# Second-layer attention: the last key in one pass, and the router products moved to the last tiles' steps

**Trace summary.** The page is one execution under the profiler, slowest core; times in us unless marked ns, Lnnn a source line. Parts: engine busy times, 40 slices in busy tenths (PEclk is TensorE's granted clock), DMA queues, the critical chain, the costliest instruction groups (busy, mean ns, idle before and its releaser), DMA issues. The chain is left out here.

```text
span 1886.6 us, 39015 instructions
## 1 busy us (share of the span) xinstructions
PE 1739.7 (92%) x15084; PEld 1356.7 (72%) x15085; DVE 955.5 (51%) x1534; ACT 641.3 (34%) x1342; POOL 519.6 (28%) x400
## 2 busy tenths in 40 slices
PE   6999999999977999589999977985999999999996
PEld 5777777777755878478888843654888888888885
DVE  2444444444435776447457215756353774738800
ACT  2333333333323111135555423322333333333332
POOL 1111111111102110036555522101343443434432
PEclk9999999999987999689999978985999999999998
DMA  7311111111003000257567629605443673646512
GB/s 252 95 46 34 45 33 33 45 45 45 0 2 127 9 20 15 71 165 196 143 163 196 200 65 399 241 22 182 121 120 105 198 197 100 194 122 194 161 23 61
DMA packets 113771, 211.50 MB, mean 112 GB/s; under 512 B 8872, under 2 KB 29992, under 8 KB 113648
## 3 DMA queue, kind: packets, MB, share of 16 engines
q1 hardware_dynamic: 103376, 186.08, 30.4%
q0 software_dynamic: 10304, 24.12, 7.3%
HBM read 188.87 MB, written 23.40 MB: 113 GB/s over the span
## 5 line engine op out<-in xcount | busy, mean ns | idle before, releaser
L1475 POOL TENSOR_TENSOR x_hl<-rows,x_hh 128x512 fp32r<-128x512 f32 x138 | 192.2, 1392 | 264.3 <-ACT x_hh L1518 263.5
L1611 PE MATMUL x_YP<-x_w2l,x_hh 128*128 128x512 f32 x552 | 228.8, 414 | 1.7 <-DVE x_w2l L1423 0.9
L1581 PE MATMUL x_HP<-x_w1l,x_xh 128*128 128x512 f32 x552 | 222.4, 403 | 1.6 <-ACT x_xh L1493 1.6
L1582 PE MATMUL x_HP<-x_w1h,x_xh 128*128 128x512 f32 x552 | 218.2, 395 | 0.0
L1612 PE MATMUL x_YP<-x_w2h,x_hh 128*128 128x512 f32 x552 | 216.8, 393 | 0.0
L1421 DVE CAST x_w1h<-x_stage 128x1024 fp32r<-128x1024 f32 x88 | 98.8, 1123 | 224.7 <-PE x_HP L1586 221.7
L1503 ACT ACTIVATE rows<-x_HP 128x512 f32<-128x512 f32 x138 | 82.8, 600 | 373.3 <-PE x_HP L1586 372.5
L298 POOL TENSOR_TENSOR c_ctxl<-c_raw,c_ctxh 128x1024 fp32r<-128x1024 f32 x30 | 71.2, 2376 | 386.0 <-ACT c_ctxh L454 386.0
L1586 PE MATMUL x_HP<-x_w1h,x_xl 128*128 128x512 f32 x552 | 149.4, 393 | 0.0
L1615 PE MATMUL x_YP<-x_w2h,x_hl 128*128 128x512 f32 x552 | 148.5, 391 | 0.0
L476 ACT ACTIVATE c_sm<-c_sm,c_nmax 128x257 f32<-128x257 f32 x128 | 64.1, 503 | 207.4 <-DVE c_nmax L405 207.4
(11 more groups left out here) (340 smaller groups left out, 3291.2 us busy)
## 6 DMA issues: line engine op xcount, KB each, us to landing
x_stage<-in_w SPq DMA_DIRECT2D x192, 512.0 KB, 4.3
l_ctxT<-in_ctxT SPq DMA_DIRECT2D x32, 516.0 KB, 11.3
c_raw<-in_ctxT SPq DMA_DIRECT2D x32, 512.0 KB, 4.1
l_ctxn<-in_ctx SPq DMA_DIRECT2D x32, 512.0 KB, 9.0
c_maskt<-in_mask SPq DMA_DIRECT2D x8, 514.0 KB, 4.6
rows_out<-rows SPq DMA_DIRECT2D x16, 256.0 KB, 2.0
sums<-x SPq DMA_DIRECT2D x2, 2048.0 KB, 12.9
x<-in_x SPq DMA_DIRECT2D x1, 2048.0 KB, 13.5
```

What stands on the lines that cost most here:

```text
L1475: pool.tensor_tensor(hl[:, 4 * c:4 * c + 4, :].rearrange("p k n -> p (k n)"), g[c % 2], hh[:, 4 * c:4 * c + 4, :].rearrange("p k n -> p (k ...
L1581: pe.matmul(HP[:, c % 2, :], xh[:, k, :], w1l[:, k, cols], start=(k == 0), stop=False)
L1582: pe.matmul(HP[:, c % 2, :], xh[:, k, :], w1h[:, k, cols], start=False, stop=False)
L1611: pe.matmul(YP[:, 0, :], hh[:, k, :], w2l[:, k, :], start=(k == 0), stop=False)
```

**Timings so far.**

| | before |
|---|---|
| median of 3 runs | 1885.5 us (1882.01 to 1887.22) |
| profiled execution | 1888.42 us, span 1886.6 us |
| TensorE (PE) busy | 1739.7 us, 92% |
| VectorE (DVE) busy | 955.5 us, 51% |
| ScalarE (ACT) busy | 641.3 us, 34% |
| GpSimd (POOL) busy | 519.6 us, 28% |
| granted TensorE clock, mean | 0.946 of full speed |
| the same, 1210 to 1250 us / 1270 to 1290 us | 0.91 / 0.50 |

**Computes.**

```python
B, S, D, SK = 32, 32, 512, 257
# second layer, cross term: a linear attention, softmax over the features
n = layernorm(x)
w = einsum('bqd,bkd->bqk', n, ctx) * D ** -0.5          # 257 keys
x = x + softmax(einsum('bqk,bkd->bqd', w, ctx), axis=-1)
# second layer, self-attention: two query heads, one key and value head of 128
n = layernorm(x)
q, k, v = rope(n @ Wq), rope(n @ Wk), n @ Wv
x = x + softmax(causal(q @ k.T * 128 ** -0.5)) @ v @ Wo.T
# second layer, mixture: 8 experts, 2 per token
probs = softmax(layernorm(x) @ router_w.T)
x = x + sum_over_top2(probs, gelu(n @ w1[e]) @ w2[e])
```

**Modification.** The last key's scores are split into a high part, a low part and the high part again (96 columns in place of 32), and the last context rows into high, high and low, so that one f32r matmul over 96 rows takes the place of the f32 one. The context rows are loaded three times and split once. The row transposes (ROWST) and logits (LG) leave the loop's periods; the loop ends after period 7, and a written-out tail runs the last steps of tiles 6 and 7 with the rows and logits of all eight tiles between them. In the loop the output product (WO) comes before the head scores (SC).

```diff
-        self.ctxl = sb("ctxl", [B, D])
+        self.ctxl = sb("ctxl", [3 * B, D])
...
-        ls, lsl, lT = sb("ls", [P, SK]), sb("lsl", [P, 32]), sb("lT", [P, 3, P])
+        ls, lT = sb("ls", [P, SK]), sb("lT", [P, 2, P])
+
+        last_high, last_parts, lsl = sb("last_high", [P, 1], F32R), sb("last_parts", [P, 3]), sb("lsl", [P, 3 * B])
+        lastT, ctxl3 = sb("lastT", [3 * B, P], F32R), sb("ctxl3", [3 * B, D], F32R)
...
-        BANK = {"LS": 0, "XT1": 1, "PTT": 2, "LT": 3, "XT0": 4, "QKV": 6, "ROWST": 5, "PV": 2, "LO": 7, "OT": 1,
-                "RT": 3, "LG": 5, "SC": 4, "WO": 6}
-        ORDER = (("LS", 0), ("XT1", 1), ("PTT", 2), ("LT", 0), ("XT0", -1), ("QKV", 1), ("ROWST", 3), ("PV", 2), ("LO", 0),
-                 ("OT", 2), ("RT", 1), ("LG", 3), ("SC", 1), ("WO", 2))
-        PERIODS = range(-1, T + 3)
+        BANK = {"LS": 0, "XT1": 1, "PTT": 2, "LT": 3, "XT0": 4, "QKV": 6, "PV": 2, "LO": 7, "OT": 1,
+                "RT": 3, "SC": 4, "WO": 6}
+        ORDER = (("LS", 0), ("XT1", 1), ("PTT", 2), ("LT", 0), ("XT0", -1), ("QKV", 1), ("PV", 2), ("LO", 0),
+                 ("OT", 2), ("RT", 1), ("WO", 2), ("SC", 1))
+
+        TAIL = (("XT1", 7), ("PTT", 6), ("ROWST", 0), ("QKV", 7), ("LG", 0), ("PV", 6), ("ROWST", 1), ("OT", 6), ("LG", 1),
+                ("RT", 7), ("ROWST", 2), ("WO", 6), ("LG", 2), ("SC", 7), ("ROWST", 3), ("LG", 3), ("PTT", 7), ("ROWST", 4),
+                ("PV", 7), ("LG", 4), ("OT", 7), ("ROWST", 5), ("LG", 5), ("WO", 7), ("ROWST", 6), ("LG", 6), ("ROWST", 7), ("LG", 7))
+        PERIODS = range(-1, T)
...
                 if j == 0:
+                    pool.drain()
+                    pool.wait_ge(w_high, 1)
+                    pool.tensor_tensor(ctxl3[2 * B:, :], ctxl[2 * B:, :], ctxl3[2 * B:, :].bitcast(F32), ALU.subtract).then_inc(last_split, 1)
+                    pool.drain()
...
             def last_score(t):
                 wait_read(dve, "LS", t)
-                dve.tensor_scalar(lsl[:], tab("eye_tile").rearrange("p (t n) -> p t n", n=32)[:, t, :], ls[:, SK - 1:SK], None, ALU.mult)\
-                   .then_inc(lsl_ready, 1)
+                dve.tensor_copy(last_high[:], ls[:, SK - 1:SK])
+                dve.drain()
+                for i in (0, 2):
+                    dve.tensor_copy(last_parts[:, i:i + 1], last_high[:].bitcast(F32))
+                dve.tensor_tensor(last_parts[:, 1:2], ls[:, SK - 1:SK], last_high[:].bitcast(F32), ALU.subtract)
+                dve.drain()
+                dve.tensor_tensor(lsl[:].rearrange("p (i n) -> p i n", i=3),
+                                  tab("eye_tile").rearrange("p (t n) -> p t n", n=B)[:, t:t + 1, :].to_broadcast([P, 3, B]),
+                                  last_parts[:].unsqueeze(2).to_broadcast([P, 3, B]), ALU.mult).then_inc(lsl_ready, 1)
...
+            add_output(5)
+            low_x(7)
+            normed(2, 5, core.rows[:, 5, :])
+            rotate(7)
+            logits(0)
+            heads(6)
+            low_o(6)
+            logits(1)
+            add_output(6)
+            logits(2)
+            softmax(7)
+            normed(2, 6, core.rows[:, 6, :])
+            logits(3)
+            heads(7)
+            logits(4)
+            low_o(7)
+            logits(5)
+            add_output(7)
+            logits(6)
+            normed(2, 7, core.rows[:, 7, :])
+            logits(7)
...
-                act.activation(lT[0:32, 2, :], bank("LT", t)[0:32, 2 * P:3 * P], ACT.Copy)
-                act.activation(flat(lT[:, 0:2, :]), bank("LT", t)[:, 0:2 * P], ACT.Copy).then_inc(free[place["LT", t][0]], 1)
+                act.activation(lastT[:], bank("LT", t)[0:3 * B, 2 * P:3 * P], ACT.Copy)
+                act.activation(flat(lT[:]), bank("LT", t)[:, 0:2 * P], ACT.Copy).then_inc(free[place["LT", t][0]], 1)
...
-                pe.matmul(bank("LO", t), lT[0:32, 2, :], ctxl[:], start=True, stop=True, skip_group_check=True)
+                pe.matmul(bank("LO", t), lastT[:], ctxl3[:], start=True, stop=True, skip_group_check=True)
...
-                if is_tile(j - 3):
-                    rows_T(j - 3)
                 if is_tile(j - 2):
                     sums(j - 2)
...
                     rotated_T(j - 1)
-                if is_tile(j - 3):
-                    logits(j - 3)
+                if is_tile(j - 2):
+                    out(j - 2)
                 if is_tile(j - 1):
                     head_scores(j - 1)
-                if is_tile(j - 2):
-                    out(j - 2)
+            x_T(1, 7)
+            exps_T(6)
+            rows_T(0)
+            qkv(7)
+            logits(0)
+            sums(6)
+            rows_T(1)
+            heads_T(6)
+            logits(1)
+            rotated_T(7)
+            rows_T(2)
+            out(6)
+            logits(2)
+            head_scores(7)
+            rows_T(3)
+            logits(3)
+            exps_T(7)
+            rows_T(4)
+            sums(7)
+            logits(4)
+            heads_T(7)
+            rows_T(5)
+            logits(5)
+            out(7)
+            rows_T(6)
+            logits(6)
+            rows_T(7)
+            logits(7)
```

More of the change, by code:

```diff
@@ L1650, in load @@
             sp.dma_start(t[:], self.A[a].rearrange("(k p) n -> p k n", p=P)).then_inc(self.weights_in, 16)
-        sp.dma_start(self.ctxl[:], self.A["ctx"].rearrange("b k d -> b (k d)")[:, (SK - 1) * D:SK * D]).then_inc(self.weights_in, 16)
+        for i in range(3):
+            sp.dma_start(self.ctxl[B * i:B * i + B, :], self.A["ctx"].rearrange("b k d -> b (k d)")[:, (SK - 1) * D:SK * D])\
+              .then_inc(self.weights_in, 16)
         for j in range(2):
@@ L1693, in phase_layer1 @@
         weights_in = inputs.weights_in
-        WEIGHTS = 16 * 4
+        WEIGHTS = 16 * 6
         ctxT_in, ctxn_in = [sem(f"ctxT_in{t}") for t in range(T)], [sem(f"ctxn_in{t}") for t in range(T)]
@@ L1701, in phase_layer1 @@
         lshift, lexp = sem("lshift"), sem("lexp")
-        w_high, w_low, xh_ready, oh_ready = (sem(a) for a in ("w_high", "w_low", "xh_ready", "oh_ready"))
-        BANK = {"LS": 0, "XT1": 1, "PTT": 2, "LT": 3, "XT0": 4, "QKV": 6, "ROWST": 5, "PV": 2, "LO": 7, "OT": 1,
-                "RT": 3, "LG": 5, "SC": 4, "WO": 6}
-        ORDER = (("LS", 0), ("XT1", 1), ("PTT", 2), ("LT", 0), ("XT0", -1), ("QKV", 1), ("ROWST", 3), ("PV", 2), ("LO", 0),
-                 ("OT", 2), ("RT", 1), ("LG", 3), ("SC", 1), ("WO", 2))
-        PERIODS = range(-1, T + 3)
-        place, counts = {}, [0] * 8
[L1711 to L1715, removed]
+        w_high, w_low, xh_ready, oh_ready, last_split = (sem(a) for a in ("w_high", "w_low", "xh_ready", "oh_ready", "last_split"))
+        BANK = {"LS": 0, "XT1": 1, "PTT": 2, "LT": 3, "XT0": 4, "QKV": 6, "PV": 2, "LO": 7, "OT": 1,
[6 more added lines that the diff above has]
+        PERIODS = range(-1, T)
+        place, counts = {}, [0] * 8
+        uses = [(name, j - lag) for j in PERIODS for name, lag in ORDER if 0 <= j - lag < T]
+        for name, t in uses + list(TAIL):
+            b = (5, 0)[t % 2] if name in ("ROWST", "LG") else BANK[name]
+            counts[b] += 1
+            place[name, t] = (b, counts[b])
         def bank(name, t):
@@ L1768, in _ @@
                 if j == 0:
+                    pool.drain()
+                    pool.wait_ge(w_high, 1)
+                    pool.tensor_tensor(ctxl3[2 * B:, :], ctxl[2 * B:, :], ctxl3[2 * B:, :].bitcast(F32), ALU.subtract).then_inc(last_split, 1)
+                    pool.drain()
                     for i, (low, raw, high) in enumerate(((wqkvl, wqkv, wqkvh), (wol, wo, woh))):
-                        pool.wait_ge(w_high, i + 1)
+                        pool.wait_ge(w_high, i + 2)
                         pool.tensor_tensor(low[:], raw[:], high[:].bitcast(F32), ALU.subtract).then_inc(w_low, 1)
@@ L1777, in _ @@
                     rsqrt(1, j)
+            for t in (5, 6, 7):
+                rsqrt(2, t)
         @block.vector
@@ L1943, in _ @@
                     act.wait_ge(weights_in, WEIGHTS)
+                    act.activation(ctxl3[:], ctxl[:], ACT.Copy).then_inc(w_high, 1)
                     act.activation(flat(wqkvh[:]), flat(wqkv[:]), ACT.Copy).then_inc(w_high, 1)
                     act.activation(flat(woh[:]), flat(wo[:]), ACT.Copy).then_inc(w_high, 1)
-                if is_tile(j - 3):
-                    copy("ROWST", j - 3, flat(rowsT[:]), D)
                 if is_tile(j):
@@ L1954, in _, with rows_T @@
                     exps(j - 1)
+            def rows_T(t):
+                copy("ROWST", t, flat(rowsT[:]), D)
+            high("XT1", 7, flat(xh[:]), D, xh_ready)
+            copy("PTT", 6, flat(pT[:]), 2 * P)
+            rows_T(0)
+            rows_T(1)
+            high("OT", 6, flat(oh[:]), 2 * P, oh_ready)
+            copy("RT", 7, flat(rT[:]), W3)
+            rows_T(2)
+            rows_T(3)
+            exps(7)
+            copy("PTT", 7, flat(pT[:]), 2 * P)
+            rows_T(4)
```

(10 more changed lines are left out.)

**Predicted.** Each loop period of some 16 us was taken to close on a chain from feature product through VectorE's softmax and variance to the last output products; its terms gave about nothing, the end 2 to 3 us gained: 1883 us, range 1876 to 1889.

**After the run.** About level: a run takes 0.45% more time than it did.

The changed kernel took 1894.18 us (median of 6 runs, 1890.79 to 1898.70) beside 1885.22 us for the kernel before (6 runs): ratio 1.0045, 95% interval 1.0027 to 1.0064. It is slower, by some 8.5 us.

What follows compares the result with a forecast made beforehand.

Steps and rivals of the forecast that it cites:

- no measurable change: Whole kernel: within 0.3% of the kernel before, chance 0.61; faster by over 0.3% had 0.25, slower 0.14.
- The step that failed: Loop period: the head scores, moved behind the output product, add about 0.45 us to the chain.
- the period's sum: Loop period's chain: +0.75 - 0.45 - 0.8 + 0.45 us, about nothing per period.
- +0.75 for five VectorE operations: Last score in each period: one operation of 0.24 us becomes five with two drains, about 0.75 us more; TensorE stands still.
- -0.45 for the row transposes: Loop: taking out the row transposes removes about 0.45 us in each of the five periods that have them.
- -0.8 for the pass: Last key: one of its two passes goes, about 0.8 of 1.12 us, in all eight periods.
- the router products' 0.8 us: Loop, behind the feature product: taking these products out only lengthens TensorE's wait of 1.10 us there.
- the way to lose: Five VectorE operations cost over 1 us more in each of eight periods, tail's gain lost: 1891 us; slower chance 0.14.
- The 2 to 3 us gained at the end: Tail: router work fills waits, the last tile's scores come some 3 us later; 2 to 3 us gained.
- The waits were filled: Tail: TensorE's waits of 2.84 and 3.26 us for normed rows get filled with router work.
- the clock kept up by the denser work: Tail: denser work keeps the clock up, a condition for the 2 to 3 us gained at the end.

**Why the prediction was wrong.**

The forecast was 1883 us (1876 to 1889), no measurable change; the change took 1894.18 us beside 1885.22, ratio 1.0045 (1.0027 to 1.0064).

**The main cause is the new order in the loop, the output product ahead of the head scores.** With that order alone put into the kernel before, the kernel took 1897.00 us (ratio 1.0057, 1.0039 to 1.0075); with it alone taken out of the changed kernel, 1884.60 us (0.9996, 0.9986 to 1.0005). The rest of the change, the last key in one pass and the moved router products with their tail, comes out even.

**The step that failed** priced this order as the head scores' own 0.45 us per period, with no wait on VectorE. That term is there, but what was not seen is who waits for the scores. In the timelines VectorE takes its work in the order in which it is written: the low part of the heads, then the softmax of the head scores, then rows, sums, variance, and the next tile's last score. With the scores first, they were ready when it came to them, while TensorE did the output product. With the scores last it stands still: 9.8 us of idle time in front of the softmax over the eight tiles, 0.0 us with the order taken back, and the loop's six periods took 95.4 and 85.7 us. In a period at the full clock VectorE waits 1.27 us there, TensorE's wait for the last score grows from 0.37 to 1.17 us, and the head scores add 0.45 us at the period's end: 15.6 us from one tile's last score to the next, 14.3 us with the order taken back, so 1.3 us and not 0.45. Holding VectorE's softmax back until the output product is done, with TensorE's order left as in the faster kernel, brought the period to 15.1 us and cost most of the loss (1890.88 us, ratio 1.0037; by the ratios 7.7 of 9.2 us): so the larger part is VectorE's late start, and TensorE's new waits for the heads' parts aren't needed for it.

At the loop's end no scores of a next tile cover the delay: the last tile's rows came 15.7 us after those of the tile before, 12.7 us with the order taken back; part of the 15.7 us ran at half the clock.

**The other terms of the period's sum** were nearly right. Without the 0.45 us for the order, the forecast's +0.75 for five VectorE operations, -0.45 for the row transposes and -0.8 for the pass give -0.5 us per period; without the new order a period at the full clock took 14.3 us in place of 15.0. The six periods took 85.7 us in place of 92.5, more than that gives, as the clock fell to 0.50 once in place of three times. That the router products' 0.8 us would go into a longer wait was right as well: TensorE's wait in front of the head scores grew from 1.10 to 1.77 us. The one pass saves about 0.65 us (1.05 us to the next product before, 0.40 after; 0.8 was forecast), and the five operations cost 0.5 us (0.93 us from the first transposes to the last score's before, 1.45 with the new key alone; 0.75 was forecast). The first tile is another matter, and the forecast didn't have it: there the last score's transposes came 11.1 us after the phase's first transposes in place of 8.2, in all five kernels with the new key. Two of the five operations took 2.37 and 2.32 us there (changed kernel) and ended within 0.15 us of the end of two subtractions that GpSimd ran on the weights at that time; the kernel before has one such operation, of 2.49 us. The last key alone made no difference: 1885.52 us, ratio 0.9999 (0.9988 to 1.0009). So the five VectorE operations, which the forecast named as the way to lose, were not it.

**The 2 to 3 us gained at the end** had the wrong sign. From the transposes of the last tile's rows to the router's probabilities it took 34.5 us in place of 30.8. The waits were filled, as forecast, but TensorE's work runs in the order written too: between the last tile's heads and its output product there were 2.05 us before and 4.00 after, as row transposes and the wait for their copy came in between beside the eight router products that stood there already; 1.7 us more were lost ahead of the heads. The forecast had the clock kept up by the denser work. It was, but only for a while: the granted clock was 1.00 from about 1264 to 1276 us, where before it had fallen after 1266 us, and 0.50 between heads and output product in both kernels (eight products took 1.71 us before and 1.85 after, in place of 0.96). The Trainium skill, page "TensorE: Matmul & The Clock Gate", section "What's actually happening", has two levels of TensorE's clock, 1.2 and 2.4 GHz; the trace agrees, with these products at about twice their time. How the 3.7 us divide is not shown: the tail, too, has the output product ahead of the last tile's head scores, no run took that back, and with the order alone in the kernel before its tail took 33.3 us. With the new order taken out of the loop alone, the loop's gain of 6.8 us stands against the tail's loss of 3.7 and a start that is 1.9 us longer, and that kernel comes out even with the one before.

**Why TensorE's lighter load gave so little:** it was busy 18.2 of 20 us in the stretch from 1190 us before, and without the router products, the row transposes and the second pass the period fell from about 15.0 to 14.3 us only. In that period VectorE has two waits of 0.88 and 0.74 us left, for the exponential and for GpSimd's root, and no others of note: the period was by then set by VectorE's work and these two waits, so a hole of 1.27 us in it was not made up elsewhere. The attempt to do so, with the last score and the rows taken earlier on VectorE, only moved TensorE's wait from the last score (1.17 to 0.37 us) to the heads (at most 0.3 to 1.4 us), at 1897.61 us. The Trainium skill, page "Perfetto Trace Analysis", section "Optimization Strategy", tells to look for the gaps on the limiting engine and to make what they wait for start sooner; the 9.8 us gap and the 1884.60 us without it agree.

**What stays open** is how the loop's 9.7 us divide between the waits themselves and the clock. At the full clock the order costs 1.28 us a period, which in six periods would be 7.7 us (an estimate from the periods above). In the profile of the changed kernel three stretches of the loop ran at 0.50 (from about 1192, 1226 and 1257 us), with the order taken back one (from about 1232 us). Summed over the time windows, the clock's shortfall from its full rate came to about 7 and 1.7 us, so at most some 5 us could be due to it; one profile each doesn't tell more. The clock is not needed for a loss, though: with the new order but the last key as before, the loop took 94.8 us at a shortfall of 3.0 us, and in the kernel before 92.5 us at 5.1. Why the clock fell more often in some of these kernels isn't shown.

**What to carry to other kernels.**

Before two steps of an engine are swapped, ask of each which other engine takes it next, and what that engine does while it waits: a step whose taker has no gap left in its period belongs early, where its taker gets to it, even if its own engine must wait for it. Work taken off the engine that seems to be the limit pays only until the next one has no gap left; then a gap in that one costs its full length in every period (here 1.27 us of waiting, 1.28 us of period). Work moved to a tail is not free because the tail has waits: what stands in front of the last tile's steps delays them.

**What the runs showed of the hardware.**

Operations of VectorE on a single column took 0.14 to 0.15 us each in the loop, and the last score's five took 0.8 us from the first's start to the last's end; the wait that they caused was shorter (0.37 us with the head scores first), since TensorE's transposes covered part of it. In the first tile, while GpSimd ran long subtractions, one such operation took 2.37 us. The half clock appeared inside a loop in which TensorE was busy most of the time (15.6 to 16.5 of each 20 us from 1170 to 1250 us in the changed kernel): the longest of its waits in an undisturbed period of the changed kernel was 1.30 us, and the granted clock still fell to 0.50 three times in six periods. With the head scores first a wait of 1.77 us stood in every period, and it fell once.
